# Output product of the attention heads: two heads side by side in one transpose and one product over 128 rows

### Which function is being tuned?

```python
N, D, H = 6250, 64, 4                                  # nodes, features, heads
xh = (x @ lin_w.T).reshape(n, h, d)
...
attn = ealpha / (denom[i] + 1e-09)
out = jax.ops.segment_sum(attn[:, :, None] * xh[j], i, num_segments=n)
out = out.reshape(n, h * d)
out = out @ out_w.T + out_b                            # (6250 x 256) by (256 x 64)
out = jax.nn.elu(out) + x
...                                                    # layer norm
```

### What does the change do?

A pair of heads, 128 numbers that lie side by side in `stage`, is transposed at once into 128 partitions of PSUM: 14 transposes of 128x128 in a turn. ScalarE makes two copies of 128x896 in a turn instead of four of 64x896. The heads' matrices are stacked in pairs, so the product of a window is two matmuls over 128 rows. To fill the lower and upper half of the stacked matrix, the four small matmuls at the stage's start have 128 output rows (those of both heads of the pair), and VectorE copies out of them in two pieces. PSUM now holds all of a turn's transposes in two places, so the wait ahead of the fourth head's transposes is gone.

```diff
-            C1 = ph.sb("C1", [D, H, D])
+            C1 = ph.sb("C1", [P, H // 2, D])
...
-            XT = parts[0:D, WINDOWS * 3 * Q3 - 2 * H * WG * P:].bitcast(F32).rearrange("p (h k) -> p h k", h=H)
+            XT = parts[:, WINDOWS * 3 * Q3 - H * WG * P:].bitcast(F32).rearrange("p (h k) -> p h k", h=H // 2)
...
-                        for h in range(H):
-                            act.wait_ge(turned, g * H + (h + 1))
-                            nc.scalar.copy(XT[:, h, :], PS[0:D, (h % 3) * 2 * BANK:(h % 3) * 2 * BANK + WG * P]) \
-                                .then_inc(xt_ready, 1)
+                        for h in range(H // 2):
+                            act.wait_ge(turned, g * (H // 2) + (h + 1))
+                            nc.scalar.copy(XT[:, h, :], PS[:, h * 2 * BANK:h * 2 * BANK + WG * P]).then_inc(xt_ready, 1)
...
-                    nc.vector.tensor_copy(C1[:, :, :].rearrange("k h o -> k (h o)"),
-                                          bank(7)[0:D, 0:H * D]).then_inc(c_ready, 1)
+                    both = bank(7)[:, 0:H * D].rearrange("k (h o) -> k h o", o=D)
+                    nc.vector.tensor_copy(C1[0:D, :, :], both[0:D, 0:H:2, :]).then_inc(c_ready, 1)
+                    nc.vector.tensor_copy(C1[D:2 * D, :, :], both[D:2 * D, 1:H:2, :]).then_inc(c_ready, 1)
...
-                        dve.wait_ge(turned, g * H)
+                        dve.wait_ge(turned, g * (H // 2))
...
-                        ins = nc.tensor.matmul(bank(7)[0:D, h * D:(h + 1) * D],
-                                               Wt[:, W_LIN1 + h * D:W_LIN1 + (h + 1) * D],
+                        pair = h // 2 * 2 * D
+                        ins = nc.tensor.matmul(bank(7)[:, h * D:(h + 1) * D],
+                                               Wt[:, W_LIN1 + pair:W_LIN1 + pair + 2 * D],
                                                Wt[:, W_OUT1 + h * D:W_OUT1 + (h + 1) * D], start=True, stop=True)
...
-                        for h in range(H):
-                            if h == 3:
-                                hold(pe, "tensor", xt_ready, g * H + 1)
+                        for h in range(H // 2):
                             for j in range(WG):
-                                at = (h % 3) * 2 * BANK + j * P
-                                ins = nc.tensor.transpose(PS[0:D, at:at + P], stage[:, j, h, :], ident[:, :])
+                                at = h * 2 * BANK + j * P
+                                ins = nc.tensor.transpose(
+                                    PS[:, at:at + P], stage[:, j, 2 * h:2 * h + 2, :].rearrange("p h d -> p (h d)"), ident[:, :])
                             ins.then_inc(turned, 1)
-                        pe.wait_ge(xt_ready, g * H + H)
+                        pe.wait_ge(xt_ready, (g + 1) * (H // 2))
...
                         for j in range(WG):
-                            for h in range(H):
+                            for h in range(H // 2):
                                 ins = nc.tensor.matmul(bank(6)[:, j * D:(j + 1) * D], XT[:, h, j * P:(j + 1) * P],
-                                                       C1[:, h, :], start=(h == 0), stop=(h == H - 1))
+                                                       C1[:, h, :], start=(h == 0), stop=(h == H // 2 - 1))
```

More of the change, by code:

```diff
@@ L1517, in _ @@
                     for h in range(H):
-                        ins = nc.tensor.matmul(bank(7)[0:D, h * D:(h + 1) * D],
-                                               Wt[:, W_LIN1 + h * D:W_LIN1 + (h + 1) * D],
+                        pair = h // 2 * 2 * D
+                        ins = nc.tensor.matmul(bank(7)[:, h * D:(h + 1) * D],
+                                               Wt[:, W_LIN1 + pair:W_LIN1 + pair + 2 * D],
                                                Wt[:, W_OUT1 + h * D:W_OUT1 + (h + 1) * D], start=True, stop=True)
                     ins.then_inc(c_done, 1)
-                    pe.wait_ge(c_ready, 1)
+                    pe.wait_ge(c_ready, 2)
                     def group(g):
                         hold(pe, "tensor", staged, g + 1)
-                        for h in range(H):
-                            if h == 3:
-                                hold(pe, "tensor", xt_ready, g * H + 1)
+                        for h in range(H // 2):
                             for j in range(WG):
-                                at = (h % 3) * 2 * BANK + j * P
-                                ins = nc.tensor.transpose(PS[0:D, at:at + P], stage[:, j, h, :], ident[:, :])
+                                at = h * 2 * BANK + j * P
+                                ins = nc.tensor.transpose(
+                                    PS[:, at:at + P], stage[:, j, 2 * h:2 * h + 2, :].rearrange("p h d -> p (h d)"), ident[:, :])
                             ins.then_inc(turned, 1)
-                        pe.wait_ge(xt_ready, g * H + H)
+                        pe.wait_ge(xt_ready, (g + 1) * (H // 2))
                         if not isinstance(g, int):
```

### What does the profiler show before the change?

How to read it: one execution, slowest core, us unless ns; L and a number is a source line. 1 busy time by engine, 2 the same in 40 slices (tenths; PEclk the granted TensorE clock), 3 DMA queues, 4 the chain that set the end, 5 groups by cost and what they waited for, 6 DMA issues and landing times. The chain is left out here.

```text
span 10706.2 us, 191175 instructions
## 1 busy us (share of the span) xinstructions
PE 6654.8 (62%) x56824; PEld 5643.4 (53%) x56825; DVE 6203.6 (58%) x9514; ACT 1286.0 (12%) x2098; POOL 6561.4 (61%) x6528
## 2 busy tenths in 40 slices
PE   4334444432588888888566666666647777777565
PEld 3334444432455555556455555555526666666465
DVE  4666666514566676665411111116858888888787
ACT  0221111110000000000100000005710000000053
POOL 1777777774477777775277777772007777777500
PEclk5555555555677777777555555555558888888755
DMA  1111111121122222221122333326723333333375
GB/s 30 46 47 46 46 44 46 48 52 30 47 50 49 50 50 49 50 50 34 34 77 77 79 78 77 78 77 181 239 68 105 104 103 104 104 104 103 95 244 154
DMA packets 567272, 842.81 MB, mean 79 GB/s; under 512 B 166266, under 2 KB 228764, under 8 KB 567224
## 3 DMA queue, kind: packets, MB, share of 16 engines
q1 hardware_dynamic: 332296, 514.90, 15.0%
q0 software_dynamic: 234928, 327.28, 14.2%
HBM read 652.22 MB, written 189.42 MB: 79 GB/s over the span
## 5 line engine op out<-in xcount | busy, mean ns | idle before, releaser
L291 POOL DMA_INDIRECT gate_a_G<-gate_table,idx_now x1616 | 1533.5, 949 | 1247.2 <-DVE idx_now L312 727.5
L291 POOL DMA_INDIRECT mean_G<-x_pad,idx_now x1616 | 1758.1, 1088 | 673.5 <-issue 510.3
L291 POOL DMA_INDIRECT attention_G<-att_table,idx_now x1616 | 1670.6, 1034 | 591.9 <-issue 503.4
L291 POOL DMA_INDIRECT edge_a_G<-edge_table,idx_now x1616 | 1535.3, 950 | 766.3 <-issue 471.6
L344 PE MATMUL PS<-mean_G,mean_OH 128*128 128x65 f32 x3232 | 741.6, 421 | 1126.7 <-DMA mean_G<-x_pad,idx_now 1125.0
L1431 PE MATMUL PS<-attention_MSG,attention_OH 128*128 128x260 f32 x3232 | 1213.3, 551 | 364.1 <-DVE parts L1342 363.4
L2050 PEld LDWEIGHTS PS<-parts,gate_a_OHT 128*128 128x128 bf16 x19392 | 1351.2, 112 | 109.8 <-issue 109.8
L312 DVE COPY idx_now<-src_idx 128x8 uint32 (+1 forms) x408 | 72.1, 177 | 2285.4 <-DMA edge_a_G<-edge_table,idx_now 1285.2
L2050 PE MATMUL PS<-parts,gate_a_OHT 128*128 x19392 | 1385.8, 244 | 0.0
L344 PEld LDWEIGHTS PS<-mean_G,mean_OH 128*128 128x128 f32 x3232 | 704.5, 330 | 1177.3 <-issue 1177.3
L1431 PEld LDWEIGHTS PS<-attention_MSG,attention_OH 128*128 128x128 f32 x3232 | 864.7, 282 | 647.4 <-DVE parts L1342 470.1
(11 more groups left out here) (442 smaller groups left out, 8327.3 us busy)
## 6 DMA issues: line engine op xcount, KB each, us to landing
held<-gate_a_HS SPq DMA_DIRECT2D x202, 260.0 KB, 2.4
gate_b_HS<-held SPq DMA_DIRECT2D x202, 260.0 KB, 3.2
attention_KEYS<-key_flat SPq DMA_DIRECT2D x203, 256.0 KB
one_hots<-mean_OHB SPq DMA_DIRECT2D x202, 256.0 KB, 2.1
edge_a_KEYS<-key_flat SPq DMA_DIRECT2D x202, 256.0 KB, 3.8
held<-edge_a_HS SPq DMA_DIRECT2D x202, 256.0 KB, 2.1
edge_b_HS<-held SPq DMA_DIRECT2D x202, 256.0 KB, 3.4
edge_b_OH<-one_hots SPq DMA_DIRECT2D x202, 256.0 KB, 3.3
```

The source lines that it names most:

```text
L291: pool.indirect_dma_start(out=ring(s, u), out_offset=None, in_=table, in_offset=bass.IndirectOffsetOnAxis(ap=idx_now[:, s, u:u + 1], axis= ...
```

### What were the times without the change?

| what | value |
| --- | --- |
| measured, median of 3 (lowest, highest) | 10706.6 us (10698.0, 10714.29) |
| the profiled execution's own time, and its span | 10708.0 us, 10706.2 us |
| PE, PEld busy | 6654.8 us (62%), 5643.4 us (53%) |
| DVE, ACT busy | 6203.6 us (58%), 1286.0 us (12%) |
| POOL busy | 6561.4 us (61%) |
| granted TensorE clock, mean of the span | 0.623 |
| stage `node2`, from its first `share` to its last `add_bias` | 5027.56 to 5144.93 us |

### What was predicted before the run?

TensorE was taken to bound one stage of about 117 us; seven turns falling from 17.2 to 9.6 us save 53 us, less 6 us for the clock, so 47 us. Forecast 10,660 us, range 10,640 to 10,676.

### Faster or slower?

New time over old: 0.9952, so close to no change.

The changed kernel took 10656.6 us (median of 5, 10651.15 to 10663.69) beside 10709.05 us before (median of 5 here): ratio 0.9952, 95% interval [0.9941, 0.9963], so about 52 us or 0.5% less. The 95% interval of the saving is 40 to 63 us. Timed again later on one chip with other kernels it was 10660.3 us beside 10708.94 us, ratio 0.995 [0.9933, 0.9966].

The account below looks back on a forecast made before the run.

Parts of the forecast that it names:

- a saving of 47 us: Whole kernel: 53 us saved over the stage's seven turns, less 6 us if the last two turns never reach the higher clock.
- Instructions over 128 rows cost no more: Output product stage, TensorE: rows and weight columns cost next to nothing, so halved instructions bring 28 records to 5.4 us.
- The wait for ScalarE stays what it is: Each turn of the stage: TensorE waits 1.0 us for the second copy, the first being hidden behind the second seven transposes.
- All of the saving lies on the path: Barriers enclose the stage and its norms wait for the last turn, so the whole saving shortens the kernel.
- The rival: Other 10,590 us, mostly gather and edge stages, run 0.6% slower from shifted code and barrier times: 10,725 us; chance of slower 0.02.
- The extra copy of the stacked matrix adds 0.3 us: The second piece of the copy of the stacked matrix was to add 0.3 us.
- A turn of 9.6 us: One turn after the change: transposes 3.2 us, wait 1.0 us, product 5.4 us, against 17.2 us before.
- the pace of the product, 0.192 us a record: TensorE's product in each turn: 28 records at 0.192 us each make 5.4 us.
- the faster clock in the last two turns: Before, the last two turns took 14 us instead of 17; if the new ones never reach that clock, 6 us are given back.

### Why was the prediction right?

**The main cause.** The stage of the output product was bound by TensorE, and TensorE's time went by the number of its instructions. The change halved them in each of seven turns: 28 transposes and 56 matmul records became 14 and 28. At one and the same clock an instruction costs the same over 64 or 128 rows and with 64 or 128 weight columns: at a granted clock of 1.00, 28 transposes took 3.22 us with 64 columns and 3.23 us with 128; the product made 4.9 records in a us at 0.50 and 9.2 at 1.00, over 64 rows (the kernel before) as over 128 (a run with only the transposes paired). What counts is the number: at 0.50 the product over 128 rows took 12.21 us with 56 records and 6.24 us with 28. The seven turns went from 114.6 us to 71.8 us, and these 42.8 us are nearly all of the 45.3 us between the two profiled spans. The timed medians fell by 52 us, with an interval of 40 to 63 us (0.37% to 0.59% of 10709).

**10,660 us forecast, 10656.6 us measured: in part luck.** The forecast had a saving of 47 us, all of it in this stage. In the profiled execution the stage gave 42.8 us, less than forecast, while the timed medians differ by 52 us. The 10 us beyond the stage (7 us beyond the 45.3 between the two profiled spans) were traced to no stage; the five times of the kernel before alone range over 16 us.

**Instructions over 128 rows cost no more: right.** The prediction took this from the last layer's product, whose shapes are those of the changed kernel: seven transposes there took 1.73 us, fourteen here 3.2 us. The Trainium skill, "TensorE: Matmul & The Clock Gate", section "LDWEIGHTS (loading the stationary operand)", says that a weight load is paid by its columns and not by its rows. The trace agrees for the rows: the product's loads, over the seven turns, had a median of 330 ns over 64 rows and 333 ns over 128. For the columns it shows 177 ns with 64 and 230 ns with 128 at clock 0.50, but the loads overlap the matmuls, and the pace of the transposes did not change.

**The wait for ScalarE stays what it is: right.** TensorE waits 0.99 us for the last copy in a turn, before and after. That the four copies became two is worth nothing by itself: with the product paired alone, four copies a turn and a wait of up to 1.47 us, the whole kernel took 10644.72 us beside 10696.73 us, a gain as large as that of the whole change.

**All of the saving lies on the path: right.** The gathers of the next stage started 43.2 us earlier, and nothing later took it back. The rival, that the other stages would run 0.6% slower, did not come true.

**The extra copy of the stacked matrix adds 0.3 us: right.** From the start of the copy to the next VectorE instruction it was 0.35 us before and 0.64 us after.

**A turn of 9.6 us: too short by 0.6 us.** The turn was 10.22 us, and the seven took 71.8 us instead of 67.5. The term that was mis-sized is the pace of the product, 0.192 us a record. It came from a run of 56 records in 10.73 us of which the first 1.7 us or so ran at 2.4 GHz; a mean clock of 0.60 was read as a state, and it is a mixture of 0.50 and 1.00. The prediction allowed for the faster clock in the last two turns only, though every turn before had a stretch of it. At 0.50 throughout, as the changed kernel ran in its first profile, its 28 records took 6.03 us up to the next transposes, or 0.215 us each, where the prediction had 5.4 us. The pace at 0.50 was in a row that the prediction used only for the shapes: the last layer's product made 14 records in 3.25 us, 0.23 us each with the pipeline's start in it, and ran at 0.50 (stretch, length, busy us and instructions of PE, PEld, DVE, ACT, POOL, granted clock, DMA share, GB/s):

```profile
10629.00:10633.00 4.00, 3.25 (x14) 3.06 (x14) 0.06 (x1) 0.49 (x1) 0.00 (x0) 0.50 0.00 0
```

**What the clock gave back.** An estimate of the kernel before at 0.50 throughout, from measured pieces at that clock: 28 transposes and the wait 7.2 us (first turn with each transpose made twice), a product of 56 records 12.0 us up to the next transposes (first turn with the transposes alone paired), 19.2 us a turn, 134 us in seven. So halving the instructions is worth about 62 us at an even clock; some 20 us of that the kernel before already had from its stretches at 1.00, which the changed kernel lost. Two kernels that add useless work to the changed one fit this, as their stages were shorter, with stretches at 1.00: with every transpose made twice the seven turns took 59.0 and 55.7 us (two profiles), with 14 more records of product a turn 67.0 us, against 71.8 us. In the timed rounds the doubled transposes were 10.5 us lower in the median (10649.75 against 10660.3 us), which is within the spread of the changed kernel's times.

The two halves of the change do not add up either. Pairing the transposes alone saved 30 us, the product alone 52 us, and both together 52 us, or 49 us when timed again, each beside the kernel before in the same rounds. In their profiles each half alone had long stretches at 1.00, and the whole change none but one short one, which fits the loss.

**What stays open** is what decides the clock. Once a turn of 10.22 us had run at 0.50, all turns after it did too, in two profiles of the changed kernel and in one with four useless records put into TensorE's wait of 0.99 us. The kernels with longer turns (17.2 us before; at 0.50, 16.2 us with the transposes alone paired and 13.2 us with more records of product) all saw 1.00 again and again or for several turns. Whether the length of a turn or the moment at which it starts matters was not tried. One of the later times of the changed kernel, 10638.0 us, is 20 us below the next, and has no trace.

### What carries over to other kernels?

Where TensorE bounds a stage of float32 matmuls and transposes as small as these, they are paid by the piece: fill the rows and the weight columns, and cost the new shape from a row of the same kernel that already has it. Before using a pace from the trace, look at the granted clock in narrow windows, since a mean between 0.5 and 1 hides two paces that differ by nearly two (56 records in 12.21 us and 28 in 3.34 us here: 0.218 and 0.119 us). Where the clock of a stage differs between two kernels, judge a part of a change by its turns at one level of the clock, not by the total time.

### What did the runs show of the hardware that was not expected?

- TensorE stayed at 1.2 GHz for over 70 us though it was busy for 90% of the time, and with four useless records put into its wait for 97.5% (9.75 of each 10 us). In the run with 14 more records of product a turn it was 90% busy too (9.01 of 10 us in a window of its second turn), and there the clock rose to 2.4 GHz in the third turn.
- A stage with more work in it was shorter: with 98 useless transposes added it took 59.0 and 55.7 us, against 71.8 and 69.8 us in the two profiles without them.
- Transposes ran at the full clock: 28 in 3.23 us at a granted 1.00. The Trainium skill, "TensorE: Matmul & The Clock Gate", section "Part 4: PE-mode transpose", says that the full rate does not engage for transposes. Here 28 of them took 3.23 us at 1.00 and 6.20 us at 0.50, and a kernel that had only more of them ran more of its stage at 1.00; the measurement decides.
